# A causal mask added by 32-row products in the scores' own tiling

**Profiler page.** How to read it: one execution, slowest core, us unless ns; L and a number is a source line. 1 busy time by engine, 2 the same in 40 slices (tenths; PEclk the granted TensorE clock), 3 DMA queues, 4 the chain that set the end, 5 groups by cost and what they waited for, 6 DMA issues and landing times. The chain is left out here.

```text
span 1916.2 us, 47327 instructions
## 1 busy us (share of the span) xinstructions
PE 1554.9 (81%) x19231; PEld 1189.2 (62%) x19231; DVE 1200.8 (63%) x2575; ACT 778.5 (41%) x1278; POOL 399.6 (21%) x433
## 2 busy tenths in 40 slices
PE   5899999888357668889668996999689999994195
PEld 4677777643226358567535774888667777773195
DVE  3566666634776963679876886777646666665054
ACT  3444444331463734145411554222244444442063
POOL 0121221200013220222124220000212122222653
PEclk9999999989559769789879998999899999997598
DMA  9000000000000000010001000000020000004124
GB/s 207 2 2 2 3 2 2 3 22 0 13 1 1 1 7 1 1 38 3 2 3 41 2 2 1 1 0 0 12 78 3 2 3 2 3 2 67 54 66 126
DMA packets 58296, 37.38 MB, mean 20 GB/s; under 512 B 15762, under 2 KB 54900, under 8 KB 58100
## 3 DMA queue, kind: packets, MB, share of 16 engines
q1 hardware_dynamic: 55796, 29.82, 6.8%
q0 software_dynamic: 2304, 4.74, 0.7%
HBM read 25.08 MB, written 9.47 MB: 18 GB/s over the span
## 5 line engine op out<-in xcount | busy, mean ns | idle before, releaser
L293 PE MATMUL bank<-ctxT,even 96*128 96x256 f32 x512 | 126.2, 393 | 24.4 <-PEq L48 24.4
L811 PE MATMUL bank<-l2f_xnT,odd 128*128 (+1 forms) x512 | 132.9, 383 | 0.6 <-DVEq L2639 0.6
L310 PE MATMUL bank<-even,ctxT 96*64 96x512 f32 x512 | 124.0, 605 | 0.6 <-ACT l0x_q L421 0.3
L544 POOL TENSOR_TENSOR l0x_prob<-l0x_prob,l0x_share 128x1024 f32<-128x1024 f32 x32 | 60.9, 1904 | 296.7 <-DVE l0x_share L494 296.7
L293 PEld LDWEIGHTS bank<-ctxT,even 96*128 96x128 f32 x512 | 96.1, 198 | 37.7 <-issue 24.8
L544 POOL TENSOR_TENSOR l3x_prob<-l3x_prob,l3x_share 128x1024 f32<-128x1024 f32 x32 | 60.8, 1900 | 272.2 <-DVE l3x_share L494 272.2
L838 ACT ACTIVATE l2f_silu<-bank 128x256 f32<-128x256 f32 x128 | 49.0, 383 | 128.7 <-PE bank L811 128.7
L811 PEld LDWEIGHTS bank<-l2f_xnT,odd 128*128 128x128 f32 x512 | 88.3, 193 | 7.6 <-DVEq L2639 0.8
L826 PEld LDWEIGHTS bank<-odd,l2f_hidden 128*128 128x128 f32 x512 | 76.0, 193 | 19.3 <-DVE l2f_hidden L857 12.0
L826 PE MATMUL bank<-odd,l2f_hidden 128*128 128x128 f32 x512 | 80.3, 280 | 7.8 <-DVE l2f_hidden L857 7.7
L490 DVE TENSOR_REDUCE l0x_total<-l0x_prob 128x16 f32<-128x1024 f32 x32 | 39.0, 1220 | 67.3 <-ACT l0x_prob L430 67.3
(11 more groups left out here) (428 smaller groups left out, 3948.7 us busy)
## 6 DMA issues: line engine op xcount, KB each, us to landing
odd<-in_L_ffn_w SPq DMA_DIRECT2D x2, 1408.0 KB, 8.9
expert_rows<-l3f_blank SPq DMA_DIRECT2D x1, 2580.0 KB, 16.3
l3f_rows<-expert_rows SPq DMA_DIRECT2D x40, 64.5 KB, 1.9
odd<-in_L_ffn_W SPq DMA_DIRECT2D x10, 256.0 KB, 5.5
x<-in_x SPq DMA_DIRECT2D x4, 512.0 KB, 8.4
odd<-in_L_ffn_W SPq DMA_DIRECT2D x1, 2048.0 KB, 9.4
l3f_blank<-expert_results SPq DMA_DIRECT2D x4, 512.0 KB, 6.0
out_x<-x SPq DMA_DIRECT2D x4, 512.0 KB, 3.5
```

The source lines that it names most:

```text
L293: last = pe.matmul(ring[bank][:, e * GT:(e + 1) * GT], wk[:, p * P:(p + 1) * P], k.ctxT[0:C, g * GT:(g + 1) * GT], start=True, stop=True)
L310: last = pe.matmul(ring[b][r * SEQ:(r + 1) * SEQ, :], k.ctxT[0:C, at:at + SEQ], w[:, :, r, :], start=True, stop=True)
L544: pool.tensor_tensor(a.prob[u % 3][:, :, :], a.prob[u % 3][:, :, :], spread(a.share[u % 2][:, :], SEQ), ALU.mult).then_inc(a.prob_ready, 1)
L811: last = pe.matmul(out, self.up[:, e, c * P:(c + 1) * P], moving, start=True, stop=True)
```

**Timings so far.**

| | before |
|---|---|
| median of 3 runs | 1916.92 us (1914.87 to 1921.66) |
| profiled execution | 1917.91 us, span 1916.2 us |
| mean granted TensorE clock | 0.897 of full speed |
| TensorE products (PE) busy | 1554.9 us, 81% |
| VectorE (DVE) busy | 1200.8 us, 63% |
| ScalarE (ACT) busy | 778.5 us, 41% |
| GpSimd (POOL) busy | 399.6 us, 21% |

**Computes.**

```python
kk = jnp.concatenate([k, k_rope], axis=-1)
qq = jnp.concatenate([q, q_rope], axis=-1)
scores = jnp.einsum('bqhd,bkhd->bhqk', qq, kk) * scale          # 16 heads of 8 features
causal = jnp.tril(jnp.ones((S, S), dtype=bool))                 # S = 64
scores = jnp.where(causal[None, None], scores, jnp.finfo(scores.dtype).min)
probs = jax.nn.softmax(scores, axis=-1)
y = jnp.einsum('bhqk,bkhd->bqhd', probs, v).reshape(B, S, H)
return y @ W_o
```

**Modification.** The mask is split into two halves of 32 queries (`c`). For each half, each group of rows and each sequence of the tile, a 32-row product of a bf16 unit matrix with a bf16 mask is written into the same 64 rows of `S` that the scores' product writes. The first half covers all 64 keys; the second is added, and only over keys 32 to 63, since queries from 32 on may see all keys before that. The constants become a unit matrix of 128x128 and a mask of 128x128 in fp32, where a mask of 128x64 was; GpSimd casts them to bf16 in three instructions instead of one.

```diff
                 if mask is not None:
-                    for g in range(4):
-                        pe.matmul(S[:, g, :], k.identb[:, :], mask, start=True, stop=True)
+                    unit, bias = mask
+                    for c in range(2):
+                        first = c * GROUP
+                        for g in range(4):
+                            rows = slice(g * GROUP, (g + 1) * GROUP)
+                            for b in range(2):
+                                out = S[b * SEQ:(b + 1) * SEQ, g, :].rearrange("p (h k) -> p h k", k=SEQ)
+                                pe.matmul(out[:, :, first:SEQ], unit[rows, c, :], bias[rows, c, :, first:SEQ],
+                                          start=c == 0, stop=False, skip_group_check=True)
...
-        causal = outer.enter_context(nc.sbuf_tensor("mla_causal", [P, GROUP_HEADS * SEQ], BF16))
+        unit = outer.enter_context(nc.sbuf_tensor("mla_unit", [P, 2, SEQ], BF16))
+        causal = outer.enter_context(nc.sbuf_tensor("mla_causal", [P, 2, GROUP_HEADS, SEQ], BF16))
...
-                pool.wait_ge(const_in, 48)
-                pool.tensor_copy(causal[:, :].rearrange("p (h k) -> p h k", k=SEQ),
-                                 mask32[:, :].rearrange("p (a k) -> p a k", a=1).to_broadcast(
-                                     [P, GROUP_HEADS, SEQ])
-                                 ).then_inc(mask_ready, 1)
+                pool.wait_ge(const_in, 64)
+                pool.tensor_copy(unit[:, :, :].rearrange("p c n -> p (c n)"), unit32[:, :]).then_inc(mask_ready, 1)
+                for c in range(2):
+                    pool.tensor_copy(causal[:, c, :, :],
+                                     mask32[:, c * SEQ:(c + 1) * SEQ].rearrange("p (a k) -> p a k", a=1).to_broadcast(
+                                         [P, GROUP_HEADS, SEQ])).then_inc(mask_ready, 1)
...
-    causal = np.where(np.arange(SEQ)[None, :] <= query, 0.0, -1e30).astype(np.float32)
+    query = feature[:, None] % GROUP + GROUP * (np.arange(2 * SEQ)[None, :] // SEQ)
+    causal = np.where(np.arange(2 * SEQ)[None, :] % SEQ <= query, 0.0, -1e30).astype(np.float32)
+    unit = (np.arange(2 * SEQ)[None, :] % SEQ == query).astype(np.float32)
```

More of the change, by code:

```diff
@@ L2467, in latent_attention @@
             cos, sin = sb("cos", [P, SEQ]), sb("sin", [P, SEQ])
-            mask32 = sb("mask32", [P, SEQ])
+            mask32, unit32 = sb("mask32", [P, 2 * SEQ]), sb("unit32", [P, 2 * SEQ])
             turned_q, turned_k = sb("turned_q", [P, QUAD]), sb("turned_k", [P, QUAD])
@@ L2480, in _ @@
             def _(sp):
-                for out, name in ((cos, "const_cos"), (sin, "const_sin"), (mask32, "const_causal")):
+                for out, name in ((cos, "const_cos"), (sin, "const_sin"), (mask32, "const_causal"),
+                                  (unit32, "const_unit")):
                     sp.dma_start(out[:, :], k.dram[name]).then_inc(const_in, 16)
                 nw.load(sp, k)
-                sp.wait_ge(const_in, 48)
+                sp.wait_ge(const_in, 64)
                 sp.wait_ge(nw.masks_in, 32)
@@ L2573, in _ @@
                 tr.vector(dve)
-                dve.wait_ge(const_in, 48)
+                dve.wait_ge(const_in, 64)
                 dve.wait_ge(nw.masks_in, 32)
@@ L2596, in _ @@
                         nw.values_vector(dve, 2 * n + j, (k.r6, k.r7)[j][:, :]).then_inc(v_ready, 1)
-        narrow_attention(k, "mlaa", nw, w["o"], causal[:, :], load_next)
+        narrow_attention(k, "mlaa", nw, w["o"], (unit[:, :, :], causal[:, :, :, :]), load_next)
 def experts2(k, load_next):
@@ L2730, in shape_constants @@
     cos, sin = cos.reshape(P, SEQ), sin.reshape(P, SEQ)
-    query = feature[:, None] % SEQ
-    causal = np.where(np.arange(SEQ)[None, :] <= query, 0.0, -1e30).astype(np.float32)
+    query = feature[:, None] % GROUP + GROUP * (np.arange(2 * SEQ)[None, :] // SEQ)
+    causal = np.where(np.arange(2 * SEQ)[None, :] % SEQ <= query, 0.0, -1e30).astype(np.float32)
+    unit = (np.arange(2 * SEQ)[None, :] % SEQ == query).astype(np.float32)
     parity = (np.arange(16)[None, :] // 8 == feature[:, None] // SEQ).astype(np.float32)
     return {"const_parity": parity, "const_own": own, "const_cos": cos, "const_sin": sin,
-            "const_causal": causal}
+            "const_causal": causal, "const_unit": unit}
 def start(k, load_next):
```

**Effect.** Faster: a run takes 0.67% less time than it did.

The changed kernel took 1904.28 us (median of 6 runs, 1899.12 to 1908.73) against 1915.24 us (median of 6) for the kernel before in the same comparison, 11.0 us less. Taken over all runs instead of from the two medians, the ratio is 0.9933, with a 95% interval of 0.9911 to 0.9956, so 8 to 17 us less. The profiled execution took 1899.13 us, with a span of 1897.4 us. That is 18.8 us under the profiled span of before, but not all of it belongs to the change. The first mask product already starts 6.5 us earlier (1026.1 against 1032.6 us), and 6.2 us of that are there at the last subtraction of the unmasked attention (930.7 against 936.9 us), ahead of everything that the change touches; the granted clock up to 818 us was 0.89 against 0.87. Single executions of one kernel differ by as much: those of before ranged from 1909.68 to 1921.66 us in all. So the masked stage is read by itself.

What follows compares the result with a forecast made beforehand. It took the masked attention's single scores buffer as the bound, 4.03 us per tile. The small mask at 0.25 us plus 0.03 us for tiling, instead of 0.53 us, saves 8 us over 32 tiles: 1909 us, range 1904 to 1915.

Steps and rivals of the forecast that it cites:

- What set the end: Third layer's masked attention: the scores' only buffer sets the 4.03 us tile period; VectorE idles 20.9 us ahead of its reduction.
- a floor of 3.58 us per tile: Next limit, read from the unmasked attention: the mask costs 0.45 us per tile, at most 14 us over 32 tiles.
- The price of the small products: Masked attention, each tile: sixteen small mask products hold the scores back 0.25 us, where four large ones took 0.53 us.
- the average distance of the scores' passes: Small mask products starting as far apart as the scores' sixteen passes would take 0.28 us, against 0.17 us by columns.
- The change of tiling: TensorE's change of tiling now comes ahead of the mask in each tile and adds 0.03 us.
- Small products that run one after another: Strongest opposite case, masked attention: 1.3 us for 0.53, 32 tiles lose 25 us, 1942 us; chance of slower 0.06.
- The larger constants and their casts: Larger constants and two more GpSimd casts, about 60 us before the first use, cost nothing.

**Why the forecast had the direction right and the size too small.**

**The main cause.** The gain is the time by which the mask products hold the scores back. The scores have a single buffer, so this time is part of the loop that sets the period of a tile: 0.53 us with four 128-row products, 0.165 us with sixteen 32-row products. With the four large products put back and everything else of the change kept, the kernel took 1915.55 us, a ratio of 1.0001 to the kernel before, where the changed kernel took 1904.28 us; the period of a tile went from 3.63 back to 4.03 us.

**What set the end: right.** The forecast said that VectorE waits ahead of its reduction for TensorE, so that time saved there comes off the end, down to a floor of 3.58 us per tile that it read from the unmasked attention. With the mask left out, the masked stage ran at 3.58 us per tile and VectorE's reduction started 0.02 us after the work ahead of it ended. The change thus took 0.40 us (4.03 to 3.63 us) of the 0.45 us per tile that could be had.

**The price of the small products: wrong, and this is the step that failed.** For the time by which the small products hold the scores back, the forecast worked out two values, 0.17 us from the columns of one part of the array (256 and 128) and 0.28 us if the products start at the average distance of the scores' passes, and took 0.25 us. It measured 0.165 us. With 128 columns more on every part it measured 0.21 to 0.22 us, so columns set it: 0.05 us for 128 of them, three times that for 384. The average distance was no rate of starts. Both bursts put two products or passes on each of eight parts. In the records of one tile the first eight start within 0.05 us of each other, and the second eight begin 0.11 us after the first eight with the mask (bf16, 256 columns), but 0.22 us after them with the scores of the kernel after (fp32, 256 columns too; 0.27 us in the kernel before). So the 0.28 us that the forecast leaned towards was mostly the time of an fp32 pass on its part, about twice that of a bf16 product. The timeline of the kernel after, TensorE, in windows that end at 1097.60, 1097.61, 1097.87 and 1097.88 us, tells when the ninth of each burst starts:

```profile
1097.50 0.32 PE L2174 MATMUL bank<-mla_causal,mla_unit 32*64 32x256 bf16 x8 [0.22 <-DVE mlaa_prob L2259]
...
1097.50 0.32 PE L2174 MATMUL bank<-mla_causal,mla_unit 32*64 32x256 bf16 x9 [0.22 <-DVE mlaa_prob L2259]
...
1097.66 0.43 PE L2180 MATMUL bank<-mlaa_keys,odd 32*64 32x256 f32 x8
...
1097.66 0.59 PE L2180 MATMUL bank<-mlaa_keys,odd 32*64 32x256 f32 x9
```

**The change of tiling: mis-sized too.** The forecast added 0.03 us because the array now changes its tiling ahead of the mask; no run shows such a price. From the end of the subtraction to the first mask product it is 0.14 us before (1096.55 + 1.22 to 1097.91) and 0.15 us after (1096.12 + 1.23 to 1097.50). On the other side the large products carried a fixed price that the forecast did not name: with two of them instead of four, the scores were held back by 0.31 us, so each costs 0.11 us, and 0.09 us of the 0.53 us belongs to no product. In the changed kernel none of it is left, since 384 columns at 0.11 us for 256 make the 0.165 us alone, though the type still changes from bf16 to fp32 there. That points to the tiling. The Trainium skill says on the page "TensorEngine Tiling (Array Packing)", section "Key Properties", that a change of tiling mode drains TensorE and that parts work independently; the fixed 0.09 us and the eight parts side by side agree with it. No run here changed the tiling alone.

**A term that was missing.** From the first score product to VectorE's reduction it took 0.80 us before (1098.44 to 1099.24) and 0.76 us after (1097.66 to 1098.42). This 0.04 us was not in the sum. The kernel before, VectorE, TensorE's loads of weights (PEld) and TensorE:

```profile
1096.55 1.22 DVE L2252 TENSOR_TENSOR mlaa_prob<-bank,mlaa_top 128x1024 f32<-128x1024 f32 x1
...
1098.44 0.23 PEld L2173 LDWEIGHTS bank<-mlaa_keys,odd 32*64 32x64 f32 x16 [0.21 <-issue]
1098.44 0.69 PE L2173 MATMUL bank<-mlaa_keys,odd 32*64 32x256 f32 x16
...
1099.24 1.22 DVE L2249 TENSOR_REDUCE mlaa_top<-bank 128x16 f32<-128x1024 f32 x1 [0.46 <-PE bank L2173]
```

The kernel after:

```profile
1096.12 1.23 DVE L2259 TENSOR_TENSOR mlaa_prob<-bank,mlaa_top 128x1024 f32<-128x1024 f32 x1
...
1097.61 0.24 PEld L2180 LDWEIGHTS bank<-mlaa_keys,odd 32*64 32x64 f32 x16
1097.66 0.64 PE L2180 MATMUL bank<-mlaa_keys,odd 32*64 32x256 f32 x16
...
1098.42 1.23 DVE L2256 TENSOR_REDUCE mlaa_top<-bank 128x16 f32<-128x1024 f32 x1
```

The scores' burst is 0.05 us shorter after, and its loads of weights start 0.05 us ahead of the first score product, where they started with it before. The six traces divide in the same way: 0.69 us where 128-row products come ahead of the scores (four, two or none for the mask), 0.64 us where the small ones do. Whether the change of tiling or the loads by themselves cost this 0.05 us, and the fixed 0.09 us with it, stays open.

**The sum.** Per tile, 0.365 us less for the mask and 0.04 us less behind it make 0.40 us, and 31 periods 12.4 us. The forecast had 0.25 us per tile and 8 us: 0.085 us too much for the small products, 0.02 us too much for the change of tiling, and the 0.04 us left out. The trace gives 10.6 us for the stage, 125.5 us before and 114.9 us after. The 1.8 us between were given back in the first tiles, at the lower clock (last section). The forecast had no term for that loss, and it was luck that it brought the result nearer to the 8 us. The medians of the whole, 1915.24 and 1904.28 us, differ by 11.0 us.

**The rivals.** Small products that run one after another would have cost 25 us; they ran side by side, sixteen in 0.37 us. The larger constants and their casts were called free, and they are, as far as can be measured: the kernel that kept them and put the large products back took 1915.55 us against 1916.12 us for the kernel before. That the large products cost mainly the change of tiling is ruled out by the run with two of them: the four make 0.44 of the 0.53 us at 0.11 us each.

**What to carry to other kernels.**

When a product that only adds a constant shares a buffer with small tiled products, and its time lies in the loop that sets the period, try it in their tiling: what counted here was the number of columns on one part, 384 against 4 times 256 on the whole array. Price such a burst by the columns of its busiest part, and take a price per column only from products of the same type: 256 columns took 0.11 us on a part in bf16, and 0.22 us in each of the two recorded passes of fp32. Read the floor from a stage with the same code and without the suspect, as the unmasked attention here, before giving a range.

**What the runs showed of the hardware that was not expected.**

The clock of TensorE came back later with the smaller mask. In the 8 us up to 1031 us the kernel before had TensorE busy for 7.12 us at a granted clock of 1.00. Then the masked stage starts with few products, while VectorE and ScalarE work on the first tiles, and the granted clock falls to 0.50, the 1.2 GHz level. Busy time by stretch, columns: us, then PE, PEld, DVE, ACT, POOL busy (x instructions), granted clock, DMA share, GB/s. The kernel before:

```profile
1031.00:1035.00 4.00, 1.47 (x20) 0.54 (x20) 0.85 (x1) 1.28 (x1) 2.84 (x3) 0.81 0.59 172
1035.00:1039.00 4.00, 2.22 (x21) 0.95 (x22) 1.61 (x3) 1.06 (x1) 0.24 (x1) 0.50 1.09 215
1039.00:1043.00 4.00, 2.99 (x36) 2.15 (x37) 2.50 (x3) 1.97 (x2) 1.05 (x2) 0.84 0.51 91
1043.00:1047.00 4.00, 3.26 (x59) 2.32 (x57) 2.88 (x5) 1.97 (x2) 1.02 (x1) 1.00 0.03 6
```

The kernel after, whose stage starts 6.5 us earlier:

```profile
1025.00:1029.00 4.00, 0.81 (x32) 0.35 (x32) 1.89 (x2) 1.28 (x1) 3.08 (x3) 0.79 0.70 204
1029.00:1033.00 4.00, 3.30 (x40) 2.17 (x40) 2.30 (x3) 1.06 (x1) 1.04 (x1) 0.50 1.11 235
1033.00:1037.00 4.00, 3.15 (x65) 2.39 (x64) 2.23 (x3) 1.97 (x2) 1.04 (x1) 0.50 0.22 40
1037.00:1041.00 4.00, 4.00 (x51) 2.66 (x50) 1.94 (x4) 1.98 (x3) 0.51 (x1) 0.51 0.01 2
1041.00:1045.00 4.00, 3.93 (x98) 3.15 (x97) 3.77 (x7) 1.94 (x3) 1.42 (x2) 1.00 0.01 4
```

The kernel without a mask:

```profile
1034.00:1038.00 4.00, 2.63 (x23) 1.90 (x24) 2.56 (x3) 1.06 (x1) 1.04 (x1) 0.50 1.08 254
...
1042.00:1046.00 4.00, 4.00 (x39) 2.65 (x39) 2.17 (x4) 1.81 (x2) 0.61 (x1) 0.50 0.01 2
1046.00:1050.00 4.00, 4.00 (x46) 3.63 (x52) 2.74 (x6) 0.37 (x3) 0.43 (x1) 0.50 0.00 0
1050.00:1054.00 4.00, 3.91 (x75) 2.71 (x75) 3.05 (x5) 2.55 (x4) 1.04 (x1) 0.97 0.02 4
```

Before, the low clock ends about 8 us after the first mask product (1032.6 us), after the change about 15 us after it (1026.1 us), without a mask about 18 us after the first score product (1031.95 us). The kernel with the large products put back goes with the kernel before: 0.88 in the stretch from 7 to 11 us after its first mask product (1030.0 us). It shows in the first tiles: before, VectorE's subtractions start at 1035.4, 1040.2 and 1044.3 us, so only the first period is long; after, they start at 1028.3, 1032.5, 1036.7, 1041.8 and 1045.4 us, so the first three are. The time that this takes from the gain is the length of the stage less 31 steady periods: 125.5 - 31 x 4.02 = 0.9 us before and 114.9 - 31 x 3.62 = 2.7 us after, 1.8 us more. Without a mask it is 114.5 - 31 x 3.58 = 3.5 us, which is why the stage without a mask is only 0.4 us shorter than with the small one. The order is a coarse one: with two large products, and with the second half of the mask over all 64 keys, the low clock also ended about 15 us after the first mask product (1032.7 and 1031.0 us), and the stages gave back 120.6 - 31 x 3.80 = 2.8 us and 116.6 - 31 x 3.67 = 2.8 us. So four large products go with the short stretch of low clock, every smaller mask with a longer one, and no mask with the longest. Why stays open. That TensorE has less to do in the first tiles cannot be read from its busy time: in the first two full stretches at 0.50 with the small mask it was busy for 3.30 and 3.15 us of 4.00, and for 2.22 us before.
